# Joining spectral rows part by part in layer 0, with a shorter scale chain in both layers

## The edit

In both layers: the statistics chain loses two VectorE links (`e2`) and a second square root; the scale chain goes from PSUM straight to ScalarE's square root, with the factor in `scale=`, and one reciprocal gives `tau`. In both layers, banks of PSUM are assigned anew (`JOIN[12]` in `Mp`, `Np` in a bank of `Jp`). In layer 0: rows 0 to 3 join behind part 4, 4 to 7 behind part 5, 8 to 11 behind part 6, 12 and 13 behind part 7, and 14 and 15 once part 7 is brought out; the rows are copied as they come. In layer 1 the joins of rows 0 to 7 stay behind part 5 and those of 8 to 15 at the end, with the copies shared out anew. The SiLU table load moves from layer 0's mixing into the pass behind it.

```diff
-        NORM_LINKS = {"squares_by_row": 4, "squares": 11, "shift": 16, "beta": 17}
+        NORM_LINKS = {"squares_by_row": 4, "squares": 9, "shift": 14, "beta": 15}
...
-            link(nc.vector.tensor_scalar(ve[:, :], ve[:, :], 1.0 / (H * W * 2), EPS, ALU.mult, ALU.add))
-            link(nc.vector.tensor_tensor(e2[:, :], mc[:, :], mc[:, :], ALU.mult))
-            link(nc.vector.tensor_tensor(e2[:, :], e2[:, :], ve[:, :], ALU.add), "squares")
+            link(nc.vector.tensor_scalar(ve[:, :], ve[:, :], 1.0 / (H * W * 2), EPS, ALU.mult, ALU.add), "squares")
...
             nc.scalar.activation(t0[:, :], ve[:, :], ACT.Sqrt).then_inc(norm_roots, 1)
-            nc.scalar.activation(t1[:, :], e2[:, :], ACT.Sqrt).then_inc(norm_roots, 1)
...
-                Np = Mp[:, 2 * G + C:2 * G + C + 1]
-
                 Jp = [c.enter_context(nc.psum_tensor(f"Jp{i}_m{layer}", [P, CH], F32)) for i in range(3)]
-                JOIN = {0: Jp[0][0:2 * R2], 4: Jp[0][2 * R2:], 8: Jp[1][0:2 * R2], 12: Jp[1][2 * R2:]}
+                Np = (Jp[1][:, 4 * C:4 * C + 1], Jp[2][:, 0:1])[layer]
+                JOIN = {0: Jp[0][0:2 * R2, 0:4 * C], 4: Jp[0][2 * R2:, 0:4 * C], 8: Jp[1][0:2 * R2, 0:4 * C],
+                        12: Mp[0:2 * R2, 4 * C:]}
...
@@ VectorE, mixing @@
-                    bring_out(v)
+                    bring_out(v, range(PARTS - 1))
+                    if layer == 0:
+                        v.wait_ge(joined_rows, 1)
+                        for to, bank in rows_of(4):
+                            nc.vector.tensor_copy(to, bank)
+                    bring_out(v, range(PARTS - 1, PARTS))
+                    if layer == 0:
+                        v.wait_ge(joined_rows, 2)
+                        for to, bank in rows_of(8):
+                            nc.vector.tensor_copy(to, bank)
 
                     v.wait_ge(squared, PARTS)
                     link(nc.vector.tensor_reduce(norm[:, :], squares[:, :], AX.X, ALU.add))
-                    link(nc.vector.tensor_tensor(norm[0:1, :], norm[0:1, :], bsum[:, :], ALU.add), "norms")
-                    v.wait_ge(pe_s, 1)
-                    link(nc.vector.tensor_scalar(t0[:, :], Np, 2.0, 1e-30, ALU.mult, ALU.add), "norm_sums")
+
+                    link(nc.vector.scalar_tensor_tensor(out=norm[0:1, :], in0=norm[0:1, :], scalar=1e-30, in1=bsum[:, :],
+                                                        op0=ALU.add, op1=ALU.add), "norms")
+                    v.wait_ge(rows_out, 1)
+                    nc.vector.tensor_tensor(Qf[0:1, :, 0], Qf[0:1, :, 0], beta[:, :], ALU.add)
+                    if layer == 0:
+                        v.wait_ge(joined_rows, 3)
+                        nc.vector.tensor_copy(*rows_of(12)[1])
+                    else:
+                        for to, bank in rows_of(4):
+                            nc.vector.tensor_copy(to, bank)
                     v.wait_ge(roots, 1)
-                    link(nc.vector.reciprocal(tau[:, :], t1[:, :]))
-                    link(nc.vector.tensor_scalar(tau[:, :], tau[:, :], 1024.0, None, ALU.mult))
-                    link(nc.vector.reciprocal(itau[:, :], tau[:, :]))
+                    link(nc.vector.reciprocal(tau[:, :], itau[:, :]))
...
                         link(nc.vector.tensor_scalar(Wskip[:, :], Wq[:, :, :].rearrange("p k c -> p (k c)"), tau[:, 0:1], None, ALU.mult))
-
-
-                    v.wait_ge(joined_rows, 2)
-                    for to, bank in rows_of(12):
-                        nc.vector.tensor_copy(to, bank)
-                    v.wait_ge(rows_out, 1)
-                    link(nc.vector.tensor_tensor(Qf[0:1, :, 0], Qf[0:1, :, 0], beta[:, :], ALU.add), "rows")
+                        v.wait_ge(joined_rows, 2)
+                        for to, bank in rows_of(8):
+                            nc.vector.tensor_copy(to, bank)
...
@@ ScalarE, mixing @@
-                    for b in range(PARTS):
+                    for b in range(PARTS - 1):
                         square(b)
                     act.wait_ge(joined_rows, 1)
-                    for to, bank in (*rows_of(0), *rows_of(4), *(rows_of_first() if layer == 0 else ())):
+                    for to, bank in (*rows_of(0), *(rows_of_first() if layer == 0 else ())):
                         last = nc.scalar.activation(to, bank, ACT.Copy)
                     last.then_inc(rows_out, 1)
-                    act.wait_ge(dv, at["norm_sums"])
-                    nc.scalar.activation(t1[:, :], t0[:, :], ACT.Sqrt).then_inc(roots, 1)
+                    square(PARTS - 1)
                     if layer == 0:
-
-                        nc.scalar.activation(mc[:, :], ve[:, :], ACT.Silu)
-                    act.wait_ge(joined_rows, 2)
-                    for to, bank in rows_of(8):
+                        act.wait_ge(joined_rows, 3)
+                        to, bank = rows_of(12)[0]
                         nc.scalar.activation(to, bank, ACT.Copy)
+                    act.wait_ge(pe_s, 1)
+                    nc.scalar.activation(itau[:, :], Np, ACT.Sqrt, scale=2.0 / 1024 ** 2).then_inc(roots, 1)
+                    if layer == 1:
+                        act.wait_ge(joined_rows, 3)
+                        for to, bank in rows_of(12):
+                            nc.scalar.activation(to, bank, ACT.Copy)
...
@@ TensorE, mixing @@
+                    def join_rows(k, count):
+
+                        pe.wait_ge(out_v, (k + count) // 2)
+                        k4, own = k // 4 * 4, slice(C * (k % 4), C * (k % 4 + count))
+                        for a in range(4):
+                            last = nc.tensor.matmul(JOIN[k4][:, own], join[:, 0],
+                                                    Ob[:, a, k:k + count, :].rearrange("p k c -> p (k c)"),
+                                                    start=a == 0, stop=a == 3)
+                        return last
...
-                        if b == JOIN_BEHIND:
-
+                        if b == 4:
                             pe.wait_ge(join_in, 16)
-                            join_rows(0, range(4)).then_inc(joined_rows, 1)
-                    join_rows(8, range(1))
+                        if layer == 0 and b == 4:
+                            join_rows(0, 4)
+                            join_first()
+                        elif b == 5:
+                            if layer == 1:
+                                join_rows(0, 4)
+                            join_rows(4, 4).then_inc(joined_rows, 1)
+                        elif layer == 0 and b == 6:
+                            join_rows(8, 4).then_inc(joined_rows, 1)
+                        elif layer == 0 and b == 7:
+                            join_rows(12, 2)
+                    if layer == 0:
+                        join_rows(14, 2).then_inc(joined_rows, 1)
+                    else:
+
+                        join_rows(8, 4).then_inc(joined_rows, 1)
                     pe.wait_ge(dv, at["norms"])
                     nc.tensor.matmul(Np, ones[:, :], norm[:, :], start=True, stop=True).then_inc(pe_s, 1)
-                    join_rows(8, range(1, 4)).then_inc(joined_rows, 1)
+                    if layer == 1:
+                        join_rows(12, 4).then_inc(joined_rows, 1)
...
@@ ScalarE, layer 0's pass, behind the second piece of S and the last rows @@
+                            if n == 1:
+
+                                nc.scalar.activation(mc[:, :], ve[:, :], ACT.Silu)
```

More of the change, by code:

```diff
@@ L161, in program @@
         row_dev, total, own_group = keep("row_dev", [P, G]), keep("total", [P, G]), keep("own_group", [P, G])
-        mc, ve, e2, t0, t1, r, mr = (keep(name, [P, 1]) for name in ("mc", "ve", "e2", "t0", "t1", "r", "mr"))
+        mc, ve, t0, r, mr = (keep(name, [P, 1]) for name in ("mc", "ve", "t0", "r", "mr"))
         beta = keep("beta", [1, C])
@@ L642, in mixing, with bring_out @@
                 block = c.enter_context(nc.Block())
-                def bring_out(v):
+                def bring_out(v, parts):
                     own = mask[:, 10 + 4 * layer:14 + 4 * layer].unsqueeze(2).unsqueeze(3).to_broadcast([P, 4, 2, C])
-                    for b in range(PARTS):
+                    for b in parts:
                         v.wait_ge(prod, b + 1)
@@ L656, in rows_of @@
                 def rows_of(k):
-                    from_ = JOIN[k][:, 0:4 * C].rearrange("p (k c) -> p c k", c=C)
+                    from_ = JOIN[k].rearrange("p (k c) -> p c k", c=C)
                     skip, none = (1 if k == 0 and layer == 0 else 0), (1 if k == 0 else 0)
@@ L792, in _ @@
                         nc.scalar.activation(to, bank, ACT.Copy)
+                    act.wait_ge(pe_s, 1)
[4 more added lines that the diff above has]
+                            nc.scalar.activation(to, bank, ACT.Copy)
                 @block.tensor
                 def _(pe):
-                    JOIN_BEHIND = 5
@@ L810, in join_rows, with join_first @@
+                    def join_first():
```

(3 more changed lines are left out.)

## The computation

```python
# x: (8, 256, 256, 64)
def layer0(X, W_res, b_res, fw0, fw1):            # modes = 16
    res = X @ W_res + b_res
    X_ft = rfft2(X as (n, c, h, w), norm='ortho')
    top = einsum('bixy,ioxy->boxy', X_ft[:, :, :modes, :modes], w0)
    bot = einsum('bixy,ioxy->boxy', X_ft[:, :, r - modes:, :modes], w1)
    Xo = irfft2(top and bot in a field of zeros, norm='ortho')
    return silu(Xo + res)

def layer1(x, conv, skip_kernel, skip_bias):
    out = einsum('bxyi,xyio->bxyo', rfftn(x)[..., :16, :16, :], w)
    return irfftn(out in a field of zeros) + x @ skip_kernel + skip_bias

x = x + layer0(gn(x), ...)       # gn: 32 groups, eps 1e-5
x = x + layer1(gn(x), ...)
```

## Where the time went without the edit

| | us |
|---|---|
| median of 3 runs | 362.25 (361.67 to 363.35) |
| the profiled execution, its own time | 362.26 |
| its span, slowest core (others from 353.9) | 360.5 |
| TensorE matmul busy | 280.0 (78%) |
| VectorE busy | 238.2 (66%) |
| ScalarE busy | 179.3 (50%) |
| GpSimd busy | 88.8 (25%) |

### Profiler output for the unedited kernel

One profiled execution on the slowest core, in us unless ns is written; L12 is line 12 of the kernel. 1 busy time (PEld: TensorE's weight loads), 2 busy tenths in 40 slices (PEclk: granted clock), 3 DMA queues, 4 the chain that ended last, 5 costly groups with the idle time before them and its releaser, 6 DMA issues. The chain is left out here.

```text
span 360.5 us, 7572 instructions; the slowest of 8 cores (353.9 to 360.5 us)
## 1 busy us (share of the span) xinstructions
PE 280.0 (78%) x2932; PEld 176.3 (49%) x2932; DVE 238.2 (66%) x790; ACT 179.3 (50%) x315; POOL 88.8 (25%) x92
## 2 busy tenths in 40 slices
PE   0559945973974699999999999787958888779992
PEld 0112511441432499886877878345425644444541
DVE  0078759937501581387795899795949857877961
ACT  1012411343311966787865645633457567874552
POOL 0000000004000018876878888900201000000000
PEclk9998998796989759999999999956896598978998
DMA  7997999999899964696977894770700088435877
GB/s 201 306 330 249 282 333 333 349 342 335 292 310 326 333 279 155 194 290 240 285 252 235 249 264 135 241 217 4 242 3 0 2 252 333 204 151 232 337 312 291
DMA packets 14232, 87.56 MB, mean 243 GB/s; under 512 B 1812, under 2 KB 2420, under 8 KB 6772
## 3 DMA queue, kind: packets, MB, share of 16 engines
q1 hardware_dynamic: 14196, 87.08, 72.7%
HBM read 68.20 MB, written 18.87 MB: 242 GB/s over the span
## 5 line engine op out<-in xcount | busy, mean ns | idle before, releaser
L1106 POOL TENSOR_TENSOR tiles<-tiles,act_out 128x512 f32<-128x512 f32 x64 | 80.3, 1272 | 25.0 <-ACT act_out L1070 24.5
L997 PE MATMUL Rp<-Wskip,xts 128*128 128x128 f32 x512 | 71.6, 285 | 4.0 <-PEq L601 2.8
L997 PEld LDWEIGHTS Rp<-Wskip,xts 128*128 128x128 f32 x512 | 68.8, 199 | 8.7 <-issue 3.9
L225 DVE BATCH_NORM_STATS2 bst<-tiles 128x6 f32<-128x64 f32 (+1 forms) x352 | 57.3, 240 | 8.1 <-POOL tiles L1106 8.0
L225 DVE BATCH_NORM_STATS2 rows<-tiles 128x6 f32<-128x256 f32 x128 | 42.2, 408 | 27.0 <-DMA tiles<-in_x 26.9
L580 DVE TENSOR_TENSOR S<-Sp,Sh 99x512 f16<-99x512 f32 (+1 forms) x56 | 37.5, 673 | 29.6 <-ACT Sh L573 29.6
L178 PE MATMUL Yp<-tiles,tab 128*64 128x512 f32 x128 | 35.3, 702 | 27.4 <-DMA tiles<-in_x 14.3
L1070 ACT ACTIVATE act_out<-Rp,itau 128x512 f32<-128x512 f32 x64 | 43.7, 684 | 19.5 <-PE Rp L1009 18.5
L573 ACT ACTIVATE Sh<-Sp,tab 99x512 f16<-99x512 f32 (+1 forms) x56 | 38.2, 685 | 21.4 <-PE Sp L565 17.2
L593 DVE STREAM_TRANSPOSE tiles<-tiles 128x512 f32<-128x512 f32 x64 | 41.6, 682 | 0.0
L1214 PE MATMUL Rp<-tiles,Wskip 32*64 32x512 f32 x512 | 38.6, 716 | 1.9 <-PEq L601 1.9
(11 more groups left out here) (162 smaller groups left out, 285.6 us busy)
## 6 DMA issues: line engine op xcount, KB each, us to landing
tiles<-in_x SPq DMA_DIRECT2D x11, 2048.0 KB, 19.2
xts<-in_xt SPq DMA_DIRECT2D x32, 512.0 KB, 5.4
out<-xts SPq DMA_DIRECT2D x11, 1024.0 KB, 4.9
tiles<-in_fw SPq DMA_DIRECT2D x4, 2048.0 KB, 18.7
more_weights_ahead<-in_fw SPq DMA_DIRECT2D x3, 2048.0 KB, 34.1
S<-in_conv SPq DMA_DIRECT2D x6, 1024.0 KB, 8.6
out<-rows SPq DMA_DIRECT2D x5, 1024.0 KB, 4.9
xts<-in_fw SPq DMA_DIRECT2D x1, 2048.0 KB, 13.7
```

Of the source, the lines that this page charges most:

```text
L225: return nc.vector.bn_stats(bst[:, st, g, :], tiles.rearrange("p t b (w c) -> p (t b w) c", c=C)[:, :, 2 * g:2 * g + 2])
L997: last = nc.tensor.matmul(Rp[ch % BR][:, P * i:P * i + P], xts[:, u % XT, P * wp:P * wp + P], Wskip[:, :], start=i == 0, stop=False)
L1106: nc.gpsimd.tensor_tensor(chunk(ch), chunk(ch), act_out[:, ch % AO, :], ALU.add).then_inc(x1_ready, 1)
```

## Measured

The edit saved 0.86% of the run time.

| | before | changed |
|---|---|---|
| median of 20 runs each, us | 363.61 (361.67 to 371.35) | 361.69 (357.62 to 366.13) |
| ratio of the times | 1 | 0.9914 [0.9886, 0.9943] |
| the profiled execution's span, slowest core, us | 360.5 | 360.2 |
| spans of the other cores, us | from 353.9 | from 350.1 |

The ratio is 3.1 us off 362.25, which gives 359.1. The slowest cores of the two single profiles are almost alike: on cores 2 and 3 of the changed kernel the last pass took 95.5 and 97.3 us at a mean granted clock of 0.73 and 0.71, against 90.3 to 92.0 us on the other six (0.84 on cores 0 and 1). So the change has to be read stage by stage over all eight cores.

What follows compares the result with a forecast made beforehand. It took the kernel as bound by the mixing weights' arrival, then a serial tail. Terms 2.4 - 0.3 + 0.65 + 0.4 + 0.1 = 3.25 us saved gave 359.0 us, range 357.2 to 361.2.

Steps and rivals of the forecast that it cites:

- The tail of layer 0: Layer 0's mixing after the last weight part: earlier square root 0.9, two links 0.4, copies and addition 1.1; 2.4 us saved.
- The links: Layer 0's scale chain: square root at about 118.4 instead of 119.32, 0.9 us saved, and two short links at 0.2 each.
- Layer 1's tail: End of layer 1's mixing: loses the same two scale-chain links and the addition, about 0.65 us saved.
- The statistics chain: Sheds two links of 0.2 us; in layer 1 0.4 in full, as weight loads there start with the first products.
- The 0.1 us counted for layer 0: Saving from the shorter statistics chain in layer 0, counted at only 0.1 us because the DMA is already full there.
- The moved table load: The 1.28 us load moves into the next pass's ScalarE and VectorE exchange; slack hides most, 0.3 us given back.
- the earlier start carries through whole: Layer 0's pass looks bound by TensorE from its first sum on, so an earlier start should carry through.
- The rival: Low clock shifts onto two more skip-product blocks: 3.4 us go back, time 362.4; within 0.5% was given 0.17.

## Review

### Why the total was right and its parts were not

The forecast was 359.0 us; the measured ratio of 0.9914 [0.9886, 0.9943] makes 359.1 of 362.25. Two terms of its sum failed, and that the total still came out within 0.1 us is partly luck: layer 1's mixing was forecast 0.65 us shorter and took 0.6 to 0.85 longer, and the stretches found in the profiles add up to 2.0 us of the 3.1.

**The main cause.** The gain hangs on joining layer 0's rows part by part: with these joins put back to the end and all else as changed, the kernel took 0.9983 [0.9945, 1.0021] of the kernel before, against 0.9909 [0.9879, 0.9938] for the changed kernel on the same chip, and 1.0008 [0.9969, 1.0046] on another chip. In the profiles most of the gain lies between the arrival of the last weight part of layer 0 and the start of the next pass: 9.97 us before, 7.43 and 7.30 in two profiles of the changed kernel, means over eight cores. In the first of these the products of that part and their bring-out went from 3.99 to 2.68 us, as TensorE had a granted clock of 1.00 instead of 0.50 to 0.65 on seven of eight cores, and what follows from 5.98 to 4.75 us by the shorter tail. But this stretch does not account for the joins' whole effect: with the joins at the end it was 8.0 and 8.1 us, 1.9 to 2.0 shorter than before, and yet these kernels were no faster than before beyond their intervals.

**The tail of layer 0, said to save 2.4 us: the step that failed.** The links were sized well: the square root starts 1.60 us behind the last bring-out instead of 2.75, so 1.15 was saved where 0.9 was forecast, and with nothing else in the way the tail is 3.04 us, 2.9 less than before. But the block's end waits for every engine, SyncE too, and SyncE waits for a 256 KB table that is queued behind the weights and lands 22.1 us after its issue, about 1.7 us after the last work on the slowest core. So the tail alone fell by 1.2 us, from 5.98 to 4.75. The forecast took the end of the work for the end of the block; a row on that table's landing (121.0 against a work's end at 121.87 before) would have shown that only 0.9 us of room were left ahead of it on that core. Over the eight cores the next pass's first split followed the landing by 2.85 us in the mean before and by 0.4 after, so about 2.4 us could be won there, by whatever means; that this equals the forecast term is chance. With that wait moved to the table's use, the tail fell from 4.75 us in the mean to 3.03 or 3.04 on every core.

**The clock, not in the forecast.** Before, TensorE waited 4.61 us on one core for the last weights and then ran their products in 3.62 us at a granted clock of 0.50, that is 1.2 GHz; with joins moved into the waits it was 1.92 us at 1.00, 2.4 GHz. "TensorE: Matmul & The Clock Gate" of the Trainium skill, Part 1, says that the throttled state is the default and that activity releases it. The trace of this core agrees, with 1.92 us behind a join and 3.62 us behind a longer idle wait. Another core of the kernel before had the full clock behind 3.31 us of waiting, so the wait's length alone does not decide. Over the eight cores the products and their bring-out became 1.3 us shorter in one profile and 0.95 in the other. In the changed kernel itself this does not add to what the tail can win: the two stretches add up to 7.3 us at either clock. At the full clock the table's landing ends them, and a core with 4.25 us for the products had 3.03 behind them, the tail with nothing in its way. With the joins at the end (late joins) there was no such floor to hide a low clock behind: 7.25 us on a core at full clock, 9.98 on one at half. Late joins with eight more matmuls in those waits, whose sums nobody reads, came to 0.9946 [0.9911, 0.9981], halfway from late joins without them to the changed kernel; the mean span of the eight cores over the timed runs fell by 1.8 us (95% interval 0.6 to either side) against the kernel before, by 0.0 (0.7) and 0.8 (1.0) with late joins alone and by 3.0 (0.8) in the changed kernel. So work on TensorE as such carries part of the gain, about half by these figures; the rest, which must lie in when the rows come or in something not measured, has no experiment of its own.

**Layer 1's tail, said to save 0.65 us: it saved nothing.** It went from 4.90 to 5.03 and 4.92 us in two profiles (4.96 on most cores), and the products ahead of it from 12.51 to 13.23 and 13.05. The links did go, but the joins were rewritten for both layers, and four matmuls into one half of the output partitions now follow one another where before they alternated between the halves: 16 instructions take 2.86 us instead of 1.95. The forecast has no term for the joins of layer 1. In pairs again, with all else changed, the two stretches were 11.89 and 4.45 us, means of four cores. "TensorE: Matmul & The Clock Gate" of the Trainium skill, Part 3, says that small matmuls at different tile positions of the array run concurrently, and that the start partition of the output is the column of the tile. The trace agrees, with 1.95 us for the alternating order.

**The statistics chain, said to save 0.4 us in layer 1: right.** The stretch from the last SiLU to layer 1's first product went from 17.07 to 16.64 us in the median of the cores, and to 16.79 in the second profile. The 0.1 us counted for layer 0 can't be seen beside the arrival of the weights.

**The moved table load, said to cost 0.3 us: it cost 0.08.** From the first split to the first sum of the pass it is 12.50 us instead of 12.42, with the 1.28 us load in it. The pass behind it then took 97.20 us instead of 97.21 in one profile and 97.68 in the other, so that the earlier start carries through whole is not shown.

**The rival, that the earlier start brings a low clock onto two more blocks of skip products in layer 1's pass and 3.4 us go back.** In one profile of the changed kernel two cores lost 4 to 6 us in that pass at a lower granted clock (0.73 and 0.71 in the mean against 0.84), in the other none. Over the timed runs it did not come as a rule: the mean granted clock of the changed kernel's cores was 0.898, against 0.887 for the kernel before on the same chip.

**What stays open.** The stretches of the first profile add up to 2.5 (layer 0) + 0.4 (statistics) - 0.1 (table load) - 0.7 - 0.1 (layer 1) = 2.0 us, against 3.1 measured with an interval of 2.1 to 4.1. Late joins cost 2.7 us in time and 0.6 to 0.8 in that stretch of layer 0. And the changed kernel with both hindrances removed, the table's wait and the unpaired joins of layer 1, shortened its stretches by 2.5 to 3.0 us (against either profile of the changed kernel) but was timed at 0.9912 [0.9864, 0.9960]. Single profiles of eight cores, whose spans differ by 7 to 15 us in one execution, do not settle differences of this size in the slowest core.

### What to carry to other kernels

Before a tail is shortened, list everything that its barrier waits for, the queue that issues loads included, and the landing time of each: what lands just ahead of today's end is tomorrow's end, and a load that the next stage hardly needs can be waited for at its use. A wait for data is a place for work on TensorE: here joins put into such waits did not delay the products behind them, and these met the full clock on more of the cores. When small matmuls are regrouped, keep those that write different halves of the output partitions next to one another, and cost a rewritten helper in every place that calls it. And a stretch that shortens in a profile is not yet time won: check it on the timed runs.

### What the runs showed of the hardware

- The 256 KB table landed 19.7 to 22.2 us after its issue in the profiles of the kernel before and of the changed kernel, behind 2 MB loads on the same queue.
- Eight instructions of 128x256 into one half of the partitions took 1.94 us, twelve in pairs over both halves 1.52.
- The same 32 product instructions of a weight part took 1.92 us at a granted clock of 1.00 and 3.62 at 0.50. With joins or filler of 1.94 us in the waits ahead of them they and their bring-out took 2.68 us on six to eight of eight cores, with late joins on four or five, before the change on one.
